# Four row groups of scores at a time in a fused attention and expert kernel

**Profile.** One profiled execution on the slowest core, in us unless ns is written; L12 is line 12 of the kernel. 1 busy time (PEld: TensorE's weight loads), 2 busy tenths in 40 slices (PEclk: granted clock), 3 DMA queues, 4 the chain that ended last, 5 costly groups with the idle time before them and its releaser, 6 DMA issues.

```text
span 1264.4 us, 37849 instructions
## 1 busy us (share of the span) xinstructions
PE 1163.7 (92%) x12272; PEld 966.0 (76%) x12273; DVE 884.5 (70%) x3019; ACT 582.1 (46%) x1191; POOL 442.9 (35%) x354
## 2 busy tenths in 40 slices
PE   6479999999999999993399999999999999999886
PEld 5357777777777777773288888888888888888764
DVE  6768888898989898977355666655566655566553
ACT  4246666666666666651133333333333333333332
POOL 0000005060606060626344444544444544444432
PEclk9779999999999999995599999999999999999999
DMA  8312233343434243211123223233223223223221
GB/s 272 113 56 82 88 88 89 88 90 89 91 90 92 89 91 99 52 42 27 51 44 45 44 49 50 46 50 47 45 46 50 47 49 50 45 43 50 43 32 25
DMA packets 78793, 84.65 MB, mean 67 GB/s; under 512 B 25856, under 2 KB 68928, under 8 KB 78560
## 3 DMA queue, kind: packets, MB, share of 16 engines
q1 hardware_dynamic: 51856, 52.83, 15.3%
q0 software_dynamic: 25024, 28.79, 14.6%
q10 hardware_dynamic: 1808, 1.64, 0.4%
HBM read 52.76 MB, written 30.37 MB: 66 GB/s over the span
## 4 chain that ended last, share of the span: by engine, by line
PE 42%; issue 3%; DMA 3%; DVE 2%; ACT 1%; POOL 1%; POOLq 0%; ACTq 0%; DVEq 0%
PE bY L1246 21%; PE bH L1263 19%; PE bX L1230 2%; DMA x<-xln_rows,from_id 1%; DMA out_rows<-y,to_id 1%; DVE act_hi L1333 1%; ACT act_f L1286 1%; DVE y L1345 0%; DVE act_lo L1334 0%; POOL out_rows L1195 0%; POOL x L1204 0%; POOLq L1119 0%; DVEq L1160 0%; DVE xT L1327 0%; ACTq L1286 0%
## 5 line engine op out<-in xcount | busy, mean ns | idle before, releaser
L1286 ACT ACTIVATE act_f<-bH,b 128x256 f32<-128x256 f32 (+1 forms) x472 | 190.1, 454 | 391.4 <-PE bH L1263 381.3
L1263 PE MATMUL bH<-xT,w_ffn_hi 128*128 128x256 bf16 (+1 forms) x1888 | 301.7, 266 | 5.8 <-issue 4.0
L872 POOL DMA_INDIRECT table_rows<-entry,slot_i x128 | 152.2, 1189 | 414.2 <-issue 209.1
L1195 POOL DMA_INDIRECT out_rows<-y,to_id x109 | 180.5, 1656 | 290.9 <-DVE y L1345 125.3
L1263 PE MATMUL bH<-xT,w_ffn_lo 128*128 128x256 bf16 (+1 forms) x944 | 249.7, 266 | 0.0
L1246 PE MATMUL bY<-w_ffn_hi,act_hi 128*128 x872 | 238.2, 273 | 4.1 <-DVE act_lo L1334 2.8
L1246 PE MATMUL bY<-w_ffn_hi,act_lo 128*128 x872 | 237.7, 273 | 0.0
L1246 PE MATMUL bY<-w_ffn_lo,act_hi 128*128 x872 | 237.7, 273 | 0.0
L1333 DVE CAST act_hi<-act_f 128x512 bf16<-128x512 f32 (+1 forms) x236 | 95.3, 404 | 187.4 <-ACT act_f L1286 187.1
L1263 PEld LDWEIGHTS bH<-xT,w_ffn_hi 128*128 x1888 | 174.6, 98 | 33.5 <-issue 8.3
L1334 DVE TENSOR_TENSOR act_lo<-act_f,act_hi 128x512 bf16<-128x512 f32 (+1 forms) x236 | 153.8, 652 | 8.1
(11 more groups left out here) (211 smaller groups left out, 2019.1 us busy)
## 6 DMA issues: line engine op xcount, KB each, us to landing
w_stage<-in_w_ffn SPq DMA_DIRECT2D x32, 512.0 KB, 4.5
out_rows<-h SPq DMA_DIRECT2D x32, 204.0 KB
xln_rows<-x SPq DMA_DIRECT2D x32, 204.0 KB
h<-in_txt SPq DMA_DIRECT2D x32, 154.0 KB
h_again<-in_txt SPq DMA_DIRECT2D x32, 154.0 KB
pat<-in_patches SPq DMA_DIRECT2D x12, 384.0 KB, 5.2
table_rows<-entry,slot_i POOLq DMA_INDIRECT x128, 2.9
x<-xln_rows,from_id POOLq DMA_INDIRECT x109, 2.8
```

The source lines that it names most:

```text
L872: nc.gpsimd.indirect_dma_start(dram["table"], bass.IndirectOffsetOnAxis(ap=slot_i[0:N, b, i:i + 1], axis=0), entry[0:N, b, i, :], None).th ...
L1195: nc.gpsimd.indirect_dma_start(dram["out"], bass.IndirectOffsetOnAxis(ap=to_id[:, k % 2, h:h + 1], axis=0), y[:, k % 2, h], None, compute_ ...
L1263: mm = nc.tensor.matmul(bH[b][:, f * TILE:f * TILE + P * row_parts(u)], lhs, xT[:, at, p, kc, 0:P * row_parts(u)], start=i == 0, stop=i == ...
L1286: ins = nc.scalar.activation(act_f[:, 2 * b + f, cols], bH[b][:, f * TILE:f * TILE + P * row_parts(u)], ACT.Gelu, bias=m.b1[:, bass.ds(e * ...
```

**Timings so far.**

| what | value |
|---|---|
| median of three runs | 1264.68 us (1263.17 to 1266.29) |
| the profiled execution, its own time | 1266.23 us |
| span in its trace | 1264.4 us |
| TensorE busy over the span | 1163.7 us (92%) |
| VectorE busy over the span | 884.5 us (70%) |
| ScalarE busy over the span | 582.1 us (46%) |
| TensorE, VectorE, ScalarE busy from 560 to 1264 us (experts) | 640.98, 411.23, 233.55 us of 704 |

**Task.**

```python
h = patches(x) @ W                              # 25 tokens of each image
h = concatenate([h, txt], axis=1)               # (64, 102, 256)

xn = layernorm(h) * ln_w + ln_b                 # attention block
q, k = l2norm(heads(xn @ Wq)), l2norm(heads(xn @ Wk))       # 16 heads of 16
v = heads(xn @ Wv)
resonance = sigmoid((q @ k.T - 0.29514) * 15.0)             # (64, 16, 102, 102)
c = (resonance * (q @ gq)[..., :, None] * (k @ gk)[..., None, :]) @ v
h = h + c @ Wo + bo

xt = layernorm(h)                               # 8 experts, 2 per token, with a capacity
logits = xt @ Wg
out = sum of the two chosen experts' gelu(xt @ W1 + b1) @ W2 + b2, weighted
return h + out
```

**Change tried.** Four row groups, gates once per pair, parts of the order.

- `bS` becomes four banks. One call of `scores` forms all heads of a batch element, with four matmuls on four row groups of 32 in sequence where there were two; the two sigmoids of an element each read two of the banks. The two banks come from `bKT` and `bC`: the transposed queries and the expanded gates now share `bT` with the other transposes, and the context shares `bVC` with values and output.
- The gates of both elements of a pair are expanded by one group of matmuls and copied by one ScalarE instruction (`cg` holds a pair).
- The layer-normed rows `x1` are written by ScalarE (scale and bias) at the start of the next slot; VectorE only forms the shift.
- VectorE's order: the second context, the gates, then the residual; choices and places of the experts are interleaved with the gates where they were interleaved with the inverse root. The first context is gated after seven steps of the inverse root where it was after five. The logits are still read between the two normalised halves.
- TensorE's order: output product ahead of the scores, both transposes of queries early, the logits and both contexts at the end of the slot. ScalarE's order follows.
- The rows `h` of the next pair are asked for one slot later, in the slot before their use.

```diff
-        odd_qT = sb("odd_qT", [P, PAIR, KC, N], F32)
+        odd_qT = sb("odd_qT", [P, KC, N], F32)
-        cg = sb("cg", [P, KC, N], F32)
+        cg = sb("cg", [P, PAIR, KC, N], F32)
-        bT, bQK0, bQK1, bV, bKT, bC = [pb(n) for n in ("bT", "bQK0", "bQK1", "bV", "bKT", "bC")]
-        bS = ctx.enter_context(nc.psum_tensor("bS", [P, 2, 512], F32))
+        bT, bQK0, bQK1, bVC = [pb(n) for n in ("bT", "bQK0", "bQK1", "bVC")]
+        bS = ctx.enter_context(nc.psum_tensor("bS", [P, 4, 512], F32))
...
-                if ok(-2, SLOTS):
-                    sp.wait_ge(q["x1_ready"], s + 1)
-                    load(h[:, s % 2], s + 2, h_loaded[s % 2])
+                if late(s, 1) and ok(-1, SLOTS):
+                    sp.wait_ge(q["x1_ready"], s)
+                    load(h[:, (s + 1) % 2], s + 1, h_loaded[(s + 1) % 2])
...
-                def scores(pair, b, half):
+                def scores(pair, b):
...
-                    if late(n, 1) or half:
-                        pe.wait_ge(q["sig_ready"], 2 * n + half)
+                    if late(n, 1):
+                        pe.wait_ge(q["sig_ready"], 2 * n)
                     for c in range(KC):
                         for odd in range(2):
-                            for u in range(2):
-                                first = 2 * HD * (2 * half + u)
-                                rows = slice(first, first + HD * (1 + odd))
+                            for g in range(4):
+                                rows = slice(2 * HD * g, 2 * HD * g + HD * (1 + odd))
...
+                def expand_gates():
+                    pe.wait_ge(q["gate_q_ready"], a + 1)
+                    pe.wait_ge(q["x1T_lo"], min(s, SLOTS))
+                    pe.wait_ge(q["qkT_ready"], 2 * a + 2)
...
+                def keep_x1(b):
+                    n = s - 1
+                    if b == 0:
+                        act.wait_ge(q["x1_shift_ready"], n + 1)
+                        if late(n, 1):
+                            act.wait_ge(q["x1T_done"], n)
+                    ins = nc.scalar.activation(x1[0:N, b], h[0:N, n % 2, b], ACT.Identity, bias=mv[0:N, 0, b, 0:1], scale=ln_scale[0:N, b:b + 1])
...
                 def gate_collapse(pair, b):
-                    dve.wait_ge(q["cg_ready"], n + 1)
+                    dve.wait_ge(q["col_done"], n + 1)
+                    dve.wait_ge(q["cg_ready"], pair + 1)
...
+                if ok(0, SLOTS):
+                    st.settle()
+                    v.scalar_tensor_tensor(out=mv[0:N, 0, :, 0], in0=mv[0:N, 0, :, 0], scalar=-1.0, in1=ln_scale[0:N],
+                                           op0=ALU.mult, op1=ALU.mult).then_inc(q["x1_shift_ready"], 1)
                 if has_p:
                     normalise(0)
...
-                if ok(0, SLOTS):
-                    st.settle()
-                    if late(s, 1):
-                        dve.wait_ge(q["x1T_done"], s)
-                    for b in range(PAIR):
-                        ins = v.tensor_scalar(x1[0:N, b], h[0:N, s % 2, b], mv[0:N, 0, b, 0:1], ln_scale[0:N, b:b + 1], ALU.subtract, ALU.mult)
-                    ins.then_inc(q["x1_ready"], 1)
                 if has_p:
                     normalise(1)
```

More of the change, by code:

```diff
@@ L632, in turn @@
                     pe.wait_ge(q["qn_ready"], n + 1)
-                    if late(n, 1):
+                    if b == 0:
+                        pe.wait_ge(q["x1T_lo"], min(s - 1, SLOTS))
+                        if ok(ROUTE + 1, SLOTS):
+                            pe.wait_ge(q["lg_read"], r)
+                    else:
                         pe.wait_ge(q["qkT_ready"], n)
@@ L657, in collapse @@
                     if b == 0:
-                        pe.wait_ge(q["gate_q_ready"], pair + 1)
-                    if late(n, 1):
-                        pe.wait_ge(q["c_ready"], n)
[L661 to L665, removed]
+                        pe.wait_ge(q["vgate_ready"], pair + 1)
+                        if has_p:
+                            pe.wait_ge(q["v_copied"], 2 * p + 2)
+                        elif has_o:
+                            pe.wait_ge(q["h2_ready"], o + 1)
+                    else:
+                        pe.wait_ge(q["c_ready"], n)
                     pe.wait_ge(q["sig_ready"], 2 * n + 2)
@@ L690, in project_v @@
                         pe.wait_ge(q["h2_ready"], o + 1)
-                    product(bV[0:N, 0:D + 2 * HEADS], p % 2, b, m.w_hi, m.w_lo, slice(2 * D, QKV)).then_inc(q["v_done"], 1)
+                    product(bVC[0:N, 0:D + 2 * HEADS], p % 2, b, m.w_hi, m.w_lo, slice(2 * D, QKV)).then_inc(q["v_done"], 1)
                 if has_a:
                     turn(0)
[L695 to L701, removed]
+                if has_o:
+                    pe.wait_ge(q["v_copied"], 2 * min(p, SLOTS))
+                    pe.wait_ge(q["c_ready"], 2 * o + 2)
+                    nc.tensor.matmul(bVC[0:N, :], m.ones[:, 0:N], m.bias_rows[:, OUT_AT:BIASES].unsqueeze(1).to_broadcast([P, PAIR, D]), start=True, stop=False,
+                                     skip_group_check=True)
+                    for b in range(PAIR):
+                        mm = exact(bVC[0:N, b * D:(b + 1) * D], cT, b, m.w_out, slice(0, D), first=False)
+                    mm.then_inc(q["wo_done"], 1)
                 if has_a:
-                    scores(a, 0, 0)
+                    scores(a, 0)
                 if s in place_in:
@@ L710, in slot @@
                     ranks(first, n)
[L711 to L718, removed]
-                    for b in range(PAIR):
-                        mm = exact(bV[0:N, b * D:(b + 1) * D], cT, b, m.w_out, slice(0, D), first=False)
-                    mm.then_inc(q["wo_done"], 1)
-                if has_a:
-                    scores(a, 0, 1)
+                if has_a:
+                    turn(1)
+                if has_p:
+                    project_qk(0)
+                if ok(1, SLOTS):
+                    pe.wait_ge(q["x1_ready"], s)
+                    if has_a:
+                        pe.wait_ge(q["qkT_ready"], 2 * a + 2)
+                    elif late(s, 2):
+                        pe.wait_ge(q["x1T_lo"], s - 1)
+                    transposes(x1, q["x1T_done"])
                 if has_p:
                     project_qk(1)
+                    project_v(0)
                 if has_a:
-                    turn(1)
-                    collapse(a, 0)
-                    scores(a, 1, 0)
+                    scores(a, 1)
+                    expand_gates()
+                if has_p:
+                    project_v(1)
                 if has_r:
@@ L732, in slot @@
                     pe.wait_ge(q["x1T_lo"], min(s, SLOTS))
+                    if has_a:
+                        pe.wait_ge(q["cg_ready"], a + 1)
+                    elif late(r, 1):
+                        pe.wait_ge(q["lg_read"], r)
+                    transposes(rows_of_x2(r), q["x2T_done"])
+                if has_a:
+                    collapse(a, 0)
+                if has_r:
+                    pe.wait_ge(q["x2T_ready"], r + 1)
                     if late(r, 1):
                         pe.wait_ge(q["lg_read"], r)
[L735 to L741, removed]
                     for b in range(PAIR):
@@ L744, in slot @@
                     mm.then_inc(q["lg_done"], 1)
-                if has_p:
-                    project_v(1)
                 if has_a:
@@ L760, in keep_turned @@
                     act.wait_ge(q["qkT_done"], n + 1)
-                    if late(n, 2):
-                        act.wait_ge(q["score_done"], 4 * n - 4)
+                    if late(n, 1):
+                        act.wait_ge(q["score_done"], 4 * n)
                     nc.scalar.copy(qkT[:, b], qkT_ps)
-                    nc.scalar.activation(odd_qT[:, b], qkT_ps[:, 0:KC], ACT.Copy, scale=m.odd).then_inc(q["qkT_ready"], 1)
+                    nc.scalar.activation(odd_qT[:], qkT_ps[:, 0:KC], ACT.Copy, scale=m.odd).then_inc(q["qkT_ready"], 1)
                 def keep_v(b):
@@ L770, in keep_v, with keep_gates @@
                         act.wait_ge(q["vgate_ready"], p)
-                    nc.scalar.copy(vg[0:N, b], bV[0:N, 0:D + 2 * HEADS]).then_inc(q["v_copied"], 1)
+                    nc.scalar.copy(vg[0:N, b], bVC[0:N, 0:D + 2 * HEADS]).then_inc(q["v_copied"], 1)
                 def resonance(pair, b, half):
                     n = 2 * pair + b
-                    for u in range(2):
-                        act.wait_ge(q["score_done"], 4 * n + 2 * half + u + 1)
+                    act.wait_ge(q["score_done"], 4 * n + 4)
                     if late(n, 2) and half == 0:
                         act.wait_ge(q["col_done"], n - 1)
-                    nc.scalar.activation(sig[0:N, b, half].rearrange("n u j t -> n u (j t)"), bS[0:N, :, 0:4 * N], ACT.Sigmoid,
+                    nc.scalar.activation(sig[0:N, b, half].rearrange("n u j t -> n u (j t)"), bS[0:N, 2 * half:2 * half + 2, 0:4 * N], ACT.Sigmoid,
```

(188 more changed lines are left out.)

26 lines of the change are left out of this document (12 added, 14 removed).

**Forecast.** VectorE was to set the attention slot at about 14.5 us: x1 rows 0.74 us less 0.25 us shift, 0.6 us of waits, small interleaving gains, about 1.2 us; 30 slots give 36 us, 1265 - 36 = 1229 us, range 1207 to 1256.

**Effect.** Slower: a run takes 2.6% more time than it did.

| | before | after |
|---|---|---|
| median | 1264.88 us (1263.17 to 1266.29, 4 runs) | 1296.52 us (1294.88 to 1298.41, 4 runs) |
| ratio to before | | 1.0255, 95% interval 1.0237 to 1.0272 |
| span in the trace | 1264.4 us | 1296.6 us |
| mean of 25 full slots | 15.56 us | 16.55 us |
| last logits product starts, first expert transposes start | 585.72, 619.41 us | 614.83, 651.13 us |

The change makes the kernel 31.6 us slower. All of it arises in the attention stage: the expert stage starts 31.7 us later and is as long as before. The mean of a slot is the time from the first transposes of `qn` in one slot to those 25 slots later, divided by 25 (105.54 to 494.46 us before, 100.88 to 514.53 us after).

What follows compares the result with a forecast made beforehand.

Steps and rivals of the forecast that it cites:

- TensorE counts as busy all the time: Attention stage: TensorE always busy and VectorE 88%, both near their limit, so a faster slot needs relief on both at once.
- VectorE sets the slot, at about 14.5 us: Attention slot: VectorE gains about 1.2 us, less than TensorE's 1.4 us, so VectorE sets it at about 14.5 us.
- Moving the layer-normed rows x1 to ScalarE: VectorE, per slot: x1 rows leave, 0.74 us; the shift that comes in costs an estimated 0.25 us with settling.
- The waits were to give 0.6 us back: VectorE's waits for gates' copy and output product, 0.85 us per slot together: earlier copy and product return 0.6 us.
- Four row groups run side by side as two do: TensorE's scores: if so, two of four calls per slot vanish, 4 x 0.17 us each.
- The relief of TensorE: TensorE, attention slot: two scores calls fewer save about 1.4 us per slot.
- The expert stage is as before: Expert stage: no change; only the attention stage changes.
- ScalarE takes x1 at 596 ns: ScalarE, attention stage: gains two instructions of 0.59 us and stays below 90% busy.
- The warning that named the right time: ScalarE's late order holds TensorE, logits hold VectorE: one microsecond beyond the gain costs 32 us, 1297 us; slower: chance 0.13.

**Why the prediction was wrong.**

The prediction was 1229 us, faster; the kernel takes 1296.52 us, 2.55% longer than before, outside the range of 1207 to 1256 us.

**The main cause: TensorE's clock.** The new order puts two pauses of TensorE at the start of nearly every slot. The first transposes of queries wait 0.65 to 1.04 us until VectorE has normalised the queries and read the logits out of the bank that both share now; the output product, now directly behind them, waits another 0.33 us for the second context. Before, TensorE counted as busy for 399.20 of 400 us of the stage, and its clock was 1.00. After, it falls from 1.00 to between 0.50 and 0.54 (stretches of 1.5 to 3.2 us of the windows view) in 19 of 25 full slots just there, and the eight matmuls of the output product take up to 3.6 us for 1.89. Scores, sigmoids, squares and the inverse root all come after that product, so the slot grows from about 15.4 to 16.5 us. With three idle matmuls in the first pause, whose results nobody reads, the clock is at 1.00 again (0.92 without them, 100 to 500 us) and the kernel takes 1264.87 us: 31.65 us, the whole loss, come from the clock. In that run TensorE still has to wait for the same releases, so the waits alone are not the cause.

**The step that failed first** is the opening: "TensorE counts as busy all the time", so relief on TensorE is a gain. The forecast priced every matmul at the full clock of the trace before, and did not ask what a TensorE that is relieved, and waits, does to its clock: it fell from 1.00 to 0.92 over 100 to 500 us, which cost 31.65 us.

**The second step that failed: "VectorE sets the slot, at about 14.5 us".** At full clock the slot takes 15.43 us, only 0.13 less than before, and the kernel ends at the time of before. The sum broke in its terms as follows.

- Moving the layer-normed rows x1 to ScalarE, less the shift that VectorE keeps, was to save VectorE about 0.5 us per slot. In that, 0.25 us for the shift with its settling was the author's estimate; in the kernel after, the shift takes 161 ns (median of 32), and in the slot shown VectorE's next instruction starts 0.27 us after the one ahead of the shift (349.40 and 349.67 us). Its busy time fell by 0.35 us: 353.65 of 400 us at 15.56 us a slot is 13.75 us, 347.43 of 400 at 15.43 is 13.40.
- The waits were to give 0.6 us back. With the clock held, the old ones, 12.0 us for the gates' copy and 11.2 us for the output product in 100 to 500 us (below), did go; 11.3 us for ScalarE's squares and 7.5 us for TensorE's ranks came in their place, and VectorE's idle time rose from 1.80 to 2.03 us per slot.
- That VectorE's work sets the slot was tried: with its split of the expert weights cut to 64 of 1024 columns, on top of the idle matmuls, it had 22.7 us less work in 400 us, its wait for ScalarE's squares grew by 22.2 us, and the slot fell by only 0.08 us. What holds the slot instead is in part argued. VectorE waits for the end of a chain of hand-offs: second context, output product, scores, sigmoid, transposed queries, sigmoid, squares, inverse root. With the squares ahead of the second sigmoid as well the slot fell by another 0.12 us, where 0.3 to 0.45 us was expected; by the chain of that run a loop of TensorE and VectorE through the first context then takes 15.10 us, and no run took this loop apart.

The two old waits, in VectorE's waits of the kernel before (us, times, longest), 100 to 500 us:

```profile
DVE cT L975 <- ACT cg L788: 12.0, 15, 1.0
DVE h L1026 <- PE bV L609: 11.2, 20, 0.7
```

**Where else the gain went.** With the clock held by the idle matmuls, the same 25 slots take 3.1 us less than before the change (388.92 - 385.78) and the first slot 4.0 us less (20.10 to 16.07). The slot that both places a group of tokens and has the next choice behind it takes 19.06 for 16.20 us, where VectorE waits for the ranks and makes all places ahead of the inverse root. The last logits product starts 3.8 us earlier (581.96 for 585.72), the first expert transposes 1.15 us earlier (618.26 for 619.41), and the kernel's median shows none of it. Where the gain goes after the last logits product was not traced.

**What was right.** Four row groups run side by side as two do: a call for twice the heads takes the same four steps of 0.18 us. In the timeline 32 matmuls on four row groups take 0.98 us where 16 on two took 0.97. The relief of TensorE, forecast at 1.4 us per slot, came: with the clock held it is busy for 385.23 of 400 us at 15.43 us a slot, 14.86 us, or about 14.0 us without the 0.85 us of idle matmuls (an estimate from these rows), against 15.53 us before. It did not become time. The expert stage is as before. ScalarE takes x1 at 596 ns, and its busy time stays under 75% (287.26 of 400 us with the clock held, 72%).

**The warning that named the right time.** The slower end was put at 1297 us, by ScalarE's late order holding VectorE between its two normalised halves. The time fits by luck, the mechanism does not: VectorE shows no wait ahead of the logits' copy, TensorE waits for VectorE there.

What stays open: why the clock survives the same two pauses in some slots (0.68 and 0.34 us at 433.69 us, 0.82 and 0.33 us at 418.55 us) and falls after 0.65 and 0.33 us in others was not tried.

**What to carry to other kernels.**

Here TensorE held its clock at 1.00 while it was busy for 399.20 of 400 us, and the work taken off it bought nothing, because it turned into pauses; when an order is changed, look for where TensorE will first have to wait, and what stands right behind that place. Price a slot by its loop of hand-offs as well as by the busy time of each engine: 22.7 us of work taken off VectorE turned into 22.2 us of waiting. A few idle matmuls in a suspect pause, written where nobody reads, told the cost of the clock (31.65 us) from the cost of the wait in one run.

**What the runs showed of the hardware that was not expected.**

- Pauses of 0.65 to 1.04 us and 0.33 us, 0.54 us of transposes apart, in a slot in which TensorE is otherwise nearly always busy (11.42 of the 12.12 us from 355.25 us in the slot shown), brought the granted clock from 1.00 to about half (0.55 over 3.80 us in the slot shown) in 17 of 25 slots; in two more it fell in the first pause, so that the transposes behind it took 0.91 and 0.92 us for 0.54. With at most 0.31 us of the first pause left and 0.33 to 0.40 us of the second, it held in all 25 slots.
- In the run with the smaller split, one zeroing of 128 x 32768 bf16 on GpSimd, 27.4 us long, held a single cast on VectorE until about its end: the cast started at 4.01 us and took 24.91 us, to 28.92, where its pair took 0.55 us, and the same cast 0.56 us without the zeroing (at 3.96 us, idle matmuls in the first pause only); the zeroing ran from 1.10 to 28.51 us. The next stage came 19.4 us later. With the squares moved too, the zeroing again took 27.41 us and the cast 24.96 us. The rows of the two engines' timelines, of the run with the smaller split:

```profile
1.10 27.41 POOL L230 MEMSET w_ffn_lo<- 128x32768 bf16 x1
...
4.01 24.91 DVE L328 CAST w_tok_hi<-w_tok 128x768 bf16<-128x768 f32 x1 [3.89 <-DMA w_tok<-in_w_tok]
...
30.70 0.55 DVE L328 CAST w_tok_hi<-w_tok 128x768 bf16<-128x768 f32 x1
```
